# Splitting the weights of experts 2 to 7 inside the experts' stage, with all loops written out

**Profiler page.** How to read it: one execution, slowest core, us unless ns; L and a number is a source line. 1 busy time by engine, 2 the same in 40 slices (tenths; PEclk the granted TensorE clock), 3 DMA queues, 4 the chain that set the end, 5 groups by cost and what they waited for, 6 DMA issues and landing times. The chain is left out here.

```text
span 1496.7 us, 31875 instructions
## 1 busy us (share of the span) xinstructions
PE 1402.7 (94%) x10202; PEld 1155.6 (77%) x10202; DVE 959.3 (64%) x2243; ACT 974.2 (65%) x2601; POOL 779.5 (52%) x736
## 2 busy tenths in 40 slices
PE   4799999997899999999999999999999888899997
PEld 3699999995667777777777777777777667798996
DVE  5876667644576676676667667667656568565652
ACT  4555666545788787787777777878878640345452
POOL 3476666644455554645654555555555430264633
PEclk9899999998999999999999999999999999999998
DMA  4242222100122222221222222222222236267652
GB/s 155 79 145 70 65 65 75 47 30 28 50 71 78 85 73 71 91 83 51 91 85 71 74 81 85 78 84 79 64 85 78 85 103 252 73 204 231 202 164 28
DMA packets 92392, 138.80 MB, mean 93 GB/s; under 512 B 8656, under 2 KB 61824, under 8 KB 92160
## 3 DMA queue, kind: packets, MB, share of 16 engines
q1 hardware_dynamic: 84032, 126.30, 25.9%
q0 software_dynamic: 6144, 8.39, 3.0%
q10 hardware_dynamic: 2112, 2.88, 0.6%
HBM read 87.20 MB, written 50.35 MB: 92 GB/s over the span
## 5 line engine op out<-in xcount | busy, mean ns | idle before, releaser
L1298 POOL TENSOR_TENSOR prob<-prob,share_p 128x512 f32<-128x512 f32 x256 | 274.1, 1077 | 370.4 <-DVE share_p L1404 370.4
L1398 DVE TENSOR_REDUCE shift<-bank 128x2 f32<-128x512 f32 x256 | 164.8, 685 | 242.6 <-PE bank L1057 242.5
L1196 ACT ACTIVATE prob<-bank,shift 128x256 f32<-128x256 f32 x512 | 235.5, 473 | 99.9 <-DVE shift L1398 99.9
L147 PE MATMUL bank<-wqkv_h,rowsT_h 128*128 128x512 f32 x384 | 159.8, 416 | 5.7 <-PEq L314 3.5
L1083 PE MATMUL bank<-pT,v 128*64 128x256 f32 x1024 | 138.8, 392 | 15.7 <-ACT pT L1270 15.6
L147 PE MATMUL bank<-wqkv_l,rowsT_h 128*128 128x512 f32 x384 | 152.0, 396 | 0.0
L147 PE MATMUL bank<-wqkv_h,rowsT_l 128*128 128x512 f32 x384 | 151.7, 395 | 0.0
L1057 PE MATMUL bank<-landing 64*128 64x256 f32 x1024 | 145.6, 403 | 2.7 <-ACT prob L1196 2.7
L1070 PEld LDWEIGHTS bank<-ident,prob 128*128 128x128 f32 x1024 | 110.0, 142 | 44.3 <-issue 42.1
L1293 POOL TENSOR_TENSOR raw_qk<-raw_qk,rq 128x512 f32<-128x512 f32 x128 | 138.0, 1094 | 8.4 <-DVE rq L1352 8.4
L1070 PE MATMUL bank<-ident,prob 128*128 128x128 f32 x1024 | 141.3, 281 | 0.6 <-POOL prob L1298 0.4
(11 more groups left out here) (283 smaller groups left out, 4088.9 us busy)
## 6 DMA issues: line engine op xcount, KB each, us to landing
ew_raw<-in_fc1s SPq DMA_DIRECT2D x32, 256.0 KB, 3.2
split_w1h<-ew_h SPq DMA_DIRECT2D x32, 256.0 KB, 2.1
split_w1l<-ew_l SPq DMA_DIRECT2D x32, 256.0 KB, 2.5
ew_raw<-in_fc2s SPq DMA_DIRECT2D x32, 256.0 KB, 3.0
split_w2h<-ew_h SPq DMA_DIRECT2D x32, 256.0 KB, 2.1
split_w2l<-ew_l SPq DMA_DIRECT2D x32, 256.0 KB, 2.5
ew_h<-split_w1h SPq DMA_DIRECT2D x8, 1024.0 KB
ew_l<-split_w1l SPq DMA_DIRECT2D x8, 1024.0 KB
```

Of the source, the lines that this page charges most:

```text
L147: last = nc.tensor.matmul(out, a, b, start=(n == 0), stop=(n == 3 * len(ks) - 1))
L1196: last = nc.scalar.activation(prob[at][:, n, :], score_bank[side][:, n * T:(n + 1) * T], ACT.Exp, bias=shift[:, at, n:n + 1], scale=-1.0, ...
L1298: nc.gpsimd.tensor_tensor(prob[at][:, :, :], prob[at][:, :, :], share[:, at, :].unsqueeze(2).to_broadcast([P, TT, T]), ALU.mult).then_inc( ...
L1398: nc.vector.tensor_reduce(shift[:, s % 2 * 2 + side, :], score_bank[side][:, :].rearrange("p (n m) -> p n m", n=TT), AX, ALU.min).then_inc ...
```

**Old kernel.**

- median of 3 runs: 1499.79 us (1498.65 to 1500.73)
- the profiled execution's own time: 1498.53 us
- its span in the profile: 1496.7 us, 31875 instructions
- busy, whole span: PE 94%, PEld 77%, DVE 64%, ACT 65%, POOL 52%
- 600 to 800 us (attention), busy of 200 us: PE 198.77, DVE 133.00, ACT 157.75, POOL 112.54
- 1350 to 1400 us (experts), busy of 50 us: PE 50.00, DVE 32.13, ACT 24.91, POOL 26.95
- DMA: 138.80 MB, mean 93 GB/s

**Reference program.**

```python
x = x + o @ Wout.T                                   # attention's output
tok = x.reshape(-1, d)                               # 4096 x 256
gate = softmax(tok @ Wgate.T)
vals, idx = top_k(gate.T, bs // E)                   # 8 experts x 512 tokens
g = _ln(tok[idx_flat], mlp_g, mlp_b).reshape(k_cap, E, d)
y = einsum('ked,ehd->keh', g, fc1s) + b1s            # 256 -> 1024
y = gelu(y, approximate=True)
y = einsum('keh,edh->ked', y, fc2s) + b2s            # 1024 -> 256
tok = tok.at[idx_flat].add(y * w[..., None])
```

**Change tried.** Attention now splits one piece of 128 x 512 per batch (experts 0 and 1 only, which are stored to DRAM as before). The weights of experts 2 to 7 are loaded unsplit, in a new layout with one row of 8 KB per partition, into the tile `landing`, which attention used, and are split in the experts' step: while expert t runs, VectorE makes the low parts of w1 of expert t+1 and of w2 of expert t, one piece between two of its hidden-layer subtractions; ScalarE makes the high parts of w2 of expert t+1 after its last hidden-layer copy and of w1 of expert t+2 at the end of its step. The semaphore `w2_in`, for which the second product waits, is now counted up by VectorE's four low pieces. VectorE's `build` of the routing record moves ahead in its step. All loops are replaced by written-out steps.

```diff
-        halves = [nc.dram_tensor(f"split_{n}", [2 * E, P, KT * DD // 2], F32).ap() for n in ("w1h", "w1l", "w2h", "w2l")]
+        halves = [nc.dram_tensor(f"split_{n}", [EARLY * P, KT * DD], F32).ap() for n in ("w1h", "w1l", "w2h", "w2l")]
...
+        def steps(step):
+
+            for t in range(-2, NB + 2):
                 step(t, t % 2)
...
-                        if live(t) and s % 2 == 0:
-                            wait(act, ew_in, 64, t, 16 * (s // 2 + 1))
-                            wait(act, ew_stored, 128, t, 32 * (s // 2))
-                            nc.scalar.activation(ew_h[:, :], ew_raw[:, :], ACT.Copy).then_inc(ew_hi, 1)
+                        if live(t) and s == PIECE_PAIRS[0]:
+                            wait(act, ew_piece, 32, t, 16)
+                            wait(act, ew_stored, 32, t - 1, 32)
+                            nc.scalar.activation(ew_h[:, :], ew_raw[:, :], ACT.Copy).then_inc(ew_piece, 8)
...
-                        if live(t) and s % 2 == 1:
-                            wait(dve, ew_hi, 4, t, s // 2 + 1)
-                            wait(dve, ew_stored, 128, t, 32 * (s // 2))
-                            nc.vector.tensor_tensor(ew_l[:, :], ew_raw[:, :], ew_h[:, :].bitcast(F32), ALU.subtract).then_inc(ew_lo, 1)
+                        if live(t) and s == PIECE_PAIRS[1]:
+                            wait(dve, ew_piece, 32, t, 24)
+                            wait(dve, ew_stored, 32, t - 1, 32)
+                            nc.vector.tensor_tensor(ew_l[:, :], ew_raw[:, :], ew_h[:, :].bitcast(F32), ALU.subtract).then_inc(ew_piece, 8)
...
+                    for e in range(EARLY):
+                        load_halves(sp, w1_in, (w1_h, w1_l), halves[0:2], e)
+                        load_halves(sp, w2_in, (w2_h, w2_l), halves[2:4], e)
+                    load_raw(sp, w1_raw, a["fc1s"], EARLY, 0, 0)
+                    load_raw(sp, w2_raw, a["fc2s"], EARLY, 0, 1)
...
+        def piece(w, q):
+
+            return w[:, :, :].rearrange("p k n -> p (k n)")[:, q * 512:(q + 1) * 512]
...
             def _(sp):
                 def step(t, odd):
...
+                    if there(t) and there(wide):
...
+                        sp.wait_ge(w1_in[1 - odd], (t + odd) * 16 + 32)
+                        load_raw(sp, w1_raw, a["fc1s"], wide, 1 - odd, 2 if first(t) else t * 2 + 1)
+                    if there(t) and there(narrow) and not first(t):
...
+                        sp.wait_ge(w2_in[odd], (t - odd) * 16 + 32)
+                        load_raw(sp, w2_raw, a["fc2s"], narrow, odd, t * 2 + (2 if there(wide) else 1))
...
                             nc.scalar.activation(hid_h[:, m, :], hid[:, m, :], ACT.Copy).then_inc(hid_hi, 1)
+                    if there(t) and there(new) and not first(t):
+                        act.wait_ge(raw_in, t * 32 + (0 if final(new) else 16))
+                        for q in range(4):
+                            nc.scalar.activation(piece(w2_h[1 - odd], q), w2_raw[1 - odd][:, q * 512:(q + 1) * 512], ACT.Copy).then_inc(w_hi, 1)
                     if there(new):
...
+                    later = t + 2
+                    if there(t) and there(later):
+                        act.wait_ge(raw_in, t * 32 + 16)
+                        for q in range(4):
+                            nc.scalar.activation(piece(w1_h[odd], q), w1_raw[odd][:, q * 512:(q + 1) * 512], ACT.Copy).then_inc(w_hi, 1)
...
                             vec.tensor_tensor(hid_l[:, m, :], hid[:, m, :], hid_h[:, m, :].bitcast(F32), ALU.subtract).then_inc(hid_lo, 1)
+                        if there(t) and there(new) and not first(t) and m % 2 == 0:
+                            q = m // 2
+                            dve.wait_ge(w_hi, t * 8 + q - 7)
+                            vec.tensor_tensor(piece(w1_l[1 - odd], q), w1_raw[1 - odd][:, q * 512:(q + 1) * 512],
+                                              piece(w1_h[1 - odd], q).bitcast(F32), ALU.subtract).then_inc(w1_in[1 - odd], 8)
+                        if there(t) and there(t - 2) and m % 2 == 1:
+                            q = m // 2
+                            dve.wait_ge(w_hi, t * 8 + q - 11)
+                            vec.tensor_tensor(piece(w2_l[odd], q), w2_raw[odd][:, q * 512:(q + 1) * 512],
+                                              piece(w2_h[odd], q).bitcast(F32), ALU.subtract).then_inc(w2_in[odd], 8)
...
+                    if there(latest) and not first(later):
+                        build(latest)
```

More of the change, by code:

```diff
@@ L149, in product @@
     return last
+EARLY = 2
 def build(nc, a, out):
@@ L198, in build @@
         mid.close()
-        experts(nc, a, halves, banks, ident, cols, x2_rows, logit, out, stored, sbuf, sems)
+        experts(nc, a, landing, halves, banks, ident, cols, x2_rows, logit, out, stored, sbuf, sems)
 NORM_IN, NORM_OUT, LN1_G, LN1_B, B_ADA, MLP_G, MLP_B = (0, 2, 4, 6, 8, 10, 12)
@@ L285, in first_block @@
                        "x_ready x_rooted g_ready g_rooted y_ready y_rooted centered wq_hi wv_hi wq_lo q_scaled first_links")
-        FIRST, LOOP, LAST = -4, 2, NB
-        LOOPS = NB - 5 - LOOP
+        FIRST, LAST = -4, NB
         wq_banks = [banks[i] for i in (0, 1, 2, 6, 0, 1, 2, 6)]
@@ L297, in first @@
             return isinstance(b, int) and b == 0
[L299 to L311, removed]
+        def steps(step):
+            for t in range(FIRST, LAST + 1):
                 step(t)
@@ L370, in step @@
                         sp.dma_start(x_t[:, :, :], x1_rows[0:T, :].rearrange("(t p) d -> p t d", p=P)).then_inc(x1_in, 16)
-                steps(sp, step)
+                steps(step)
                 sp.wait_ge(x1_out, 16 * NB)
@@ L514, in step @@
                         centred(5)
-                steps(pe, step)
+                steps(step)
             @block.scalar
@@ L623, in step @@
                         weight_high(5)
-                steps(act, step)
+                steps(step)
             @block.gpsimd
@@ L683, in step @@
                             hidden_low(now, g)
-                steps(pool, step)
+                steps(step)
             @block.vector
@@ L838, in step @@
                         weight_low(3)
-                steps(dve, step, link, LINKS_FIRST)
-LINKS_FIRST = 8
+                steps(step)
 TR_FILLS = [("x2", 0, 1), ("gates", 0, 3), ("proj", 0, 4), ("qk", 0, 5), ("qk", 1, 6), ("qk", 2, 7), ("h", 0, 8), ("qk", 3, 9),
@@ L862 @@
 OUT_STATS_PAIR, OUT_ROOT_PAIR, OUT_APPLY_PAIR = 7, 1, 2
+PIECE_PAIRS = 2, 3
 X2_PAIR = 6
@@ L940, in attention @@
          chunk_done, chunk_out, summed, rooted, seeded, normed, scored, lowest, exped, inverted, shared, pT_done, pT_act, pT_dve,
-         pv_done, o_hi, o_lo, x2_done, ew_in, ew_hi, ew_lo, out_spread, out_root, out_normed, links) = sems(
+         pv_done, o_hi, o_lo, x2_done, ew_piece, out_spread, out_root, out_normed, links) = sems(
             s, "x1_again_in tr_proj tr_x2 tr_gates tr_qk out_proj out_x2 out_gates out_qk "
                "chunk_done chunk_out summed rooted seeded normed scored lowest exped inverted shared pT_done pT_act pT_dve "
-               "pv_done o_hi o_lo x2_done ew_in ew_hi ew_lo out_spread out_root out_normed att_links")
+               "pv_done o_hi o_lo x2_done ew_piece out_spread out_root out_normed att_links")
         def first(b):
@@ L1000, in _, with piece, load_piece, store_piece @@
             def _(sp):
[L1001 to L1019, removed]
+                def piece(tensor, b, odd):
+                    return tensor[bass.ds((b - odd) * (P // 8), P // 4), :].rearrange("r (c n) -> (r c) n", n=512)
+                def load_piece(b, odd):
+                    sp.dma_start(ew_raw[:, :], piece(a[("fc1s", "fc2s")[odd]], b, odd)).then_inc(ew_piece, 16)
+                def store_piece(b, odd):
+                    wait(sp, ew_piece, 32, b, 32)
+                    for n, part in enumerate((ew_h, ew_l)):
+                        sp.dma_start(piece(halves[odd * 2 + n], b, odd), part[:, :].bitcast(F32)).then_inc(ew_stored, 16)
                 load_piece(0, 0)
                 def step(t, odd):
-                    pieces(t, (0,))
                     b = t - 2
@@ L1034, in step @@
                         sp.dma_start(x2[:, :, :], x1_rows[bass.ds(b * T, T), :].rearrange("(t p) d -> p t d", p=P)).then_inc(x1_again_in, 16)
-                    pieces(t, (1,))
                     b = t + 3
@@ L1039, in step @@
                         sp.dma_start(x1[:, :, :], x1_rows[bass.ds(b * T, T), :].rearrange("(t p) d -> p t d", p=P)).then_inc(x1_in, 16)
-                    pieces(t, (2,))
+                    if live(t):
+                        store_piece(t, odd)
+                    if live(t) and live(t + 1):
+                        load_piece(t + 1, 1 - odd)
                     b = t - 1
@@ L1044, in step @@
                         sp.dma_start(out[bass.ds(b * T, T), :].rearrange("(t p) d -> p t d", p=P), x2[:, :, :]).then_inc(x2_stored, 16)
-                    pieces(t, (3,))
```

(78 more changed lines are left out.)

**Outcome.** Run time went up by 0.85%.

The changed kernel takes 1511.15 us (median of 5 runs, 1510.93 to 1516.99), the kernel before 1500.59 us beside it. The ratio is 1.0085, 95% interval 1.0074 to 1.0096: the change costs 10.6 us by the medians and 12.8 us by the ratio, which uses all runs. The profiled execution took 1514.12 us and is one of the two longest of the five, so its spans add up to some more than the median.

What follows compares the result with a forecast made beforehand. TensorE was taken to bound both changed stages, attention and experts. The sum was 1499.8 - 5.4 (loop turns) - 2.5 (lighter ScalarE) + 14.4 (new wait) + 1 (clock) = 1507 us, range 1498 to 1514.

Steps and rivals of the forecast that it cites:

- four loop turns in attention: Attention loop: TensorE's four waits of 1.23 to 1.47 us for ScalarE's probabilities, taken as loop turns, vanish; 5.4 us saved.
- a lighter ScalarE: Attention's first and last batches: fewer ScalarE copies may shorten TensorE's waits, saving 2.5 us.
- a new wait of TensorE in the experts' stage: Second product of experts 2 to 7 waits for VectorE's last low weights piece: about 2.1 or 3.0 us each, 14.4 us.
- the clock: Experts' stage: the granted clock sometimes dips after pauses of that length (0.87 at 1170 to 1180 us); 1 us added.
- 8 copies and 8 subtractions more per expert: Experts' stage: they fit into gaps, as VectorE idles 0.70 us between hidden-layer subtractions and a piece needs 0.69 us.
- The rival: Relieved ScalarE removes most of 13 us of attention's first- and last-batch waits, hiding the stall: about 1495 us; chance of faster 0.13.

**Why the direction was right, and which terms were not.**

The forecast was 1507 us (range 1498 to 1514) from 1499.8 us, so a slower kernel: -5.4 us for four loop turns in attention, -2.5 us for a lighter ScalarE, +14.4 us for a new wait of TensorE in the experts' stage, +1 us for the clock. Measured were 1511.15 us beside 1500.59 us. Direction and range hold, and two of the four terms were well off.

- The main cause is the new wait at the start of an expert's second product. It asks for all four low pieces of the weights at once, and VectorE makes the last of them behind its last hidden-layer subtraction. TensorE stands idle 1.95 us in four experts and 2.77 us in two, 13.3 us in all, in a stage in which it had no idle time before. The prediction had found this wait and put it at 14.4 us. With the same wait taken quarter by quarter the kernel took 1494.1 us in place of 1511.15, and every other part of the change was still in it. From the start of the last subtraction to the second product 1.38 us were reckoned and 1.35 us measured. Most of the 1.1 us between 14.4 and 13.3 us comes from elsewhere: matmul durations overlap by some 0.07 us, which the idle time leaves out, and the last subtraction starts 0.60 us behind TensorE's last product and not 0.70 us.
- The step that was mis-sized is the clock. The prediction reasoned that a pause of this length had only sometimes lowered the granted clock, and added 1 us, from a mean of 0.87 over 10 us of the kernel before. That mean hides a stretch of over 3 us at half clock, which by itself costs over 1.5 us:

```profile
1177.50:1180.80 3.30, 2.93 (x14) 1.87 (x10) 2.47 (x6) 1.52 (x7) 0.22 (x1) 0.50 0.66 194
```

In the profiled execution of the changed kernel the clock fell to 0.50 after three of the first four pauses, for 3.4 us and at a cost of about 1.6 us each time, and again after the last two, for 3.4 and 6.8 us. With 8 or 12 dummy products in the pause, at the same start of the second product, the clock stayed at 1.00 and the kernel took 1506.05 us: the clock had cost 5.1 us by the medians and 8.1 us by the ratios. The Trainium skill ("TensorE: Matmul & The Clock Gate", section "HAM oscillation — how this bites in real kernels") tells of bursts that start at the lower clock because the waits of 3 to 5 us between them throttled it, and there the cost comes with every wait. This trace agrees only in part: the pauses are shorter, the cost came with five of the six, and behind three of these five TensorE first ran on at full clock for 0.6 to 1.4 us.
- That waits of 1.2 to 1.5 us, one per turn of the attention loop, would go with the loop and give 5.4 us was right: TensorE's wait time between 430 and 1150 us went from 5.4 us to nothing. The first block was left out of the sum: there each round of its loop cost 0.25 us more (17.77 us a round against 17.52 written out), 2.3 us in nine rounds. With the loops alone written out the kernel took 1492.4 us, 7.4 us less than the 1499.8 us of the kernel before, which fits both.
- That the lighter ScalarE would save 2.5 us in attention's first and last batches was too much. The first product of expert 0 starts at 1286.03 us with four pieces a batch and the loops written out, and between 1284.67 and 1285.63 us in the four kernels with one piece a batch: 0.4 to 1.4 us earlier, one profile each, so the size is known only as about 1 us or less. The waits in the last batch come from the chain through the shift, the exponentials and the probabilities: ScalarE itself waits 1.01 us there for VectorE's shift. They are as long with one piece a batch as with four (1.77 us twice, 2.20 us, both with the loops written out).
- That 8 copies and 8 subtractions more per expert fit into the gaps was right: with the wait mended an expert takes 24.5 us, as before.
- The rival, about 1495 us, asked that ScalarE's relief removes most of 13 us of waits in attention's first and last batches. It did not happen. The 13 us are only the waits for the probabilities, too; all of TensorE's waits in these batches add up to 21.8 us (340 to 430 and 1150 to 1225 us).

The sum, with measured terms: 1500.6 - 7.4 (loops) - 0.8 (lighter ScalarE) + 13.3 (pauses) + 5.1 to 8.1 (clock) = 1510.8 to 1513.8 us, beside 1511.15 us measured. The 5.1 us is itself a difference from 1511.15 us, so the independent part of this test is the sum without the clock, 1505.7 us, beside 1506.05 us with the pauses filled. The forecast of 1507 us was 4 us low: the clock term was too low by 4 to 7 us and the relief of ScalarE counted about 1.7 us too high, which a pause term up to 1.1 us too high and 2 us of loop turns left out made up in part. That it came so near is in part luck, as these errors have different signs.

So the net of 10.6 us is the difference of larger parts: taking the pieces out of attention saved about 1 us or less, as TensorE was the limit there, the loops gave 7.4 us, and one wait took 17 us (1511.15 less 1494.10), its clock included.

**What to carry to other kernels.**

When a producer moves next to a consumer in the busiest stage, look at what the consumer's first instruction waits for: one semaphore count for a whole tile makes it wait for the last piece, while it needs the last quarter only some 2 us later. Waiting piece by piece was worth 17 us here, with the same work on every engine. A short pause of TensorE should be priced with the half clock that may follow it, read in windows short enough to show it, and two changes that come together (loops written out, work moved) should be timed one by one: here the 7.4 us of the loops hid part of what the wait lost.

**What the runs showed of the hardware.**

- Pauses of 1.95 and 2.77 us were followed by stretches at a granted clock of 0.50 (products of 256 columns 0.21 us apart instead of 0.12), 3.4 us long four times and 6.8 us once. The fall came 1.4, 0.6 and 0.6 us after TensorE had gone on behind three pauses of 1.95 us, and 0.1 and 0.7 us before it went on behind the two of 2.77 us. The fourth pause of 1.95 us was followed by no such stretch, and in attention's first batches of the kernel before pauses of 2.51 and 2.20 us left the clock at 1.00 (370 to 440 us): the length of the pause alone did not decide it. The five runs of this kernel spread over 6.1 us (1510.93 to 1516.99), those of the one with filled pauses over 1.3 us; that the number of such stretches differs from run to run would explain it, but only one execution was profiled.
- A turn of the attention loop held ScalarE for 1.98 to 2.22 us. The Trainium skill ("Advanced Engine Details and Errata", section "Control Flow Timing") puts a compare-and-branch at about 108 ns. No run here times a branch by itself; against that figure the measured turn is some twenty times as long, so the branch alone would not be its cost. No run takes the turn apart, and what fills it stays open.
- A float32 product of 128 x 128 by 128 columns makes two records and took 0.22 us of TensorE.
